# Third attention of a two-layer decoder: rows further ahead, another order in a step, later divisions, and the keys turned in two places by two engines

## The chip, the cores and the metric

One core of a Trainium2 chip runs the whole kernel, one launch. The metric is device time in microseconds (us). TensorE is PE, VectorE is DVE, ScalarE is ACT, GpSimd is POOL, and SyncE (SP) issues most of the DMAs.

## What is computed

The reference is a post-norm decoder of two layers on x of 4 x 256 tokens of 256 features: a gated slot attention, a state-space block, a mixture of 64 experts, then a linear attention, a cross attention over the context with rotary positions (here the third attention), and a ternary feed-forward. The part that the change touches is the cross attention:

```python
q = (x @ Wq).reshape(b, n, 32, 8)
k, v = jnp.split(ctx @ Wkv, 2, axis=-1)      # each reshaped to (b, 256, 32, 8)
q = apply_axial_rope(q, pos_map)
k = apply_axial_rope(k, ctx_pos_map)
logits = jnp.einsum('bqhd,bkhd->bhqk', q, k) * scale
w = jax.nn.softmax(logits, axis=-1)
attn = jnp.einsum('bhqk,bkhd->bqhd', w, v)
return attn.reshape(b, n, 256) @ Wout + bout
```

## The kernel before, in words

Each engine has its own hand-written instruction stream; semaphores join them, so the order in which Python emits the calls is the order of each engine.

**Keys.** The 32 heads are taken as 16 pairs (XPAIRS). The rotated keys of all 1024 context tokens lie token by token in `k_st`, each head as a slot of 64 bf16 columns (six slots of split parts, three for the shift, the rest zero). They are turned to head by token in `ksT`: per pair, 8 transposes on TensorE into one PSUM bank (L939 to L945) and one copy on ScalarE (L1547 to L1549). This runs while GpSimd gathers the experts' rows back from DRAM (L1285 to L1290, 48 indirect DMAs over 8 buffers) and VectorE accumulates them (L2018 to L2026). Later comes the linear attention with its output product (`project_att(0)`, L1012), a layer norm, `turn_x(3)` (L1015) and the query product (L1017 to L1023).

**Units.** The third attention works in four groups (XGROUPS) of four pairs; a group has 16 items (a batch and a pair) in 8 steps of two items, 32 steps in all. Two bank pairs of PSUM (4 and 5, 6 and 7) are handed in turn to "units", in the order of the list UNITS (L66 to L85): `rows` r (the logits of one batch and pair, whose maxima VectorE takes, L1043 and L2113), `shift` g (the negated maxima of a group turned to rows, L1055 and L2129), `divide` n (numerators and denominators sorted by `sort_heads`, L1090, divided on VectorE, L2133) and one `total`. A unit's TensorE work waits until the unit two places ahead of it is free (`unit_banks`, L1036); TensorE, VectorE and the list follow one order.

**Shift.** When the 16 row units of a group are done, VectorE splits the negated maxima into three bf16 parts (`split_shift`, L2119), TensorE turns them (`turn_shift`), VectorE copies them out (`keep_shift`), and SP stores them to DRAM and loads them into three partitions of `qsT` (L588 to L595). The first `columns` of the group waits for that load (L1066).

**A step** (`attend`, L1101) is, on TensorE: the `columns` of two items (logits of keys by queries, already shifted, over three PSUM banks, so the second waits for an exponential of the first, L1068), the `values` of the two items before (L1077), then two `rows` units of later groups, then what the step has of divisions or shift. ScalarE takes the exponentials (`probs`, L1585) and after every second step copies the values out of bank 2 into `att_raw` (`keep_raw`, L1590), of which there are four buffers; a buffer is free once its division has been sorted. Divisions 2g stand in the fifth step of group g, divisions 2g + 1 in the first step of the next group, the last behind the loop. Before the loop, 22 rows units are done (L1125 to L1130, 16 + AHEAD), with the turning of the queries and the first shift among them. Behind the loop the output product `project_att(1)` (L1138) waits for the last unit; VectorE then adds its tiles in `add_att(1)` (L2081). VectorE's own work on the ternary weights (`size_of`, `ternary_step`, L2143 to L2160) stands in the last two groups.

The wait that a change of the order meets first, in `unit_banks` and `columns`:

```python
k = UNIT[kind, n]
if k >= 2:
    pe.wait_ge(unit_free, k - 1)
return 4 + 2 * (k % 2)
...
if b == 0:
    pe.wait_ge(shifted, 32 * (g + 1))
if u >= 2:
    pe.wait_ge(prob_ready, u - 1)
```

Of the kernel before, what the change touches and what calls it, by code (L numbers as in the profile page):

```python
# [16 lines left out]
P = 128  # L17
# [43 lines left out]
ITEMS = B * GP  # L61
STEPS = ITEMS // 2

AHEAD = 6
COL_BANKS = (0, 1, 3)
UNITS = []  # L66
for r in range(16 + AHEAD):
    UNITS.append(("rows", r))
    if r == 17:
        UNITS.append(("shift", 0))  # L70
for g in range(XGROUPS):
    for st in range(STEPS):
        for r in (16 * (g + 1) + AHEAD + 2 * st, 16 * (g + 1) + AHEAD + 2 * st + 1):
            if r < B * XPAIRS:
                UNITS.append(("rows", r))
        if st == 0 and g:
            UNITS.append(("divide", 2 * g - 1))
        if st == 1 and g == XGROUPS - 1:
            UNITS.append(("total", 0))
        if st == 4:  # L80
            UNITS.append(("divide", 2 * g))
        if st == 5 and g + 1 < XGROUPS:
            UNITS.append(("shift", g + 1))
UNITS.append(("divide", 2 * XGROUPS - 1))
UNIT = {u: k for k, u in enumerate(UNITS)}  # L85

# [13 lines left out]
def build(nc, a, out):  # L100

    with ExitStack() as ctx:
# [334 lines left out]
        heads_turned = sem("heads_turned")  # L437
        qsT_copied = sem("qsT_copied")
        ksT_copied = sem("ksT_copied")
        unit_ready = sem("unit_ready")  # L440
        unit_free = sem("unit_free")
        shifted = sem("shifted")
# [158 lines left out]
        def _(pe):  # L601
# [336 lines left out]
            pe.wait_ge(stacked, 6)  # L938
            for n in range(XPAIRS):  # L939
                if n >= 4:  # L940
                    pe.wait_ge(ksT_copied, n - 3)
                for t in range(TILES):
                    last = nc.tensor.transpose(bank(n % 4).bitcast(BF16)[:, t * P:(t + 1) * P],
                                               k_st[:, t, 2 * n:2 * n + 2, :].rearrange("p a b -> p (a b)"), ident_bf[:])
                last.then_inc(heads_turned, 1)  # L945

            pe.wait_ge(ksT_copied, XPAIRS)
            turn_x(2)
            copy_x_wait(2)
            pe.wait_ge(layer_loaded, 240)  # L950
# [48 lines left out]
            def project_att(n, w):  # L999
                for t in range(TILES):  # L1000
# [9 lines left out]
            pe.wait_ge(kv_masked, B * KD)  # L1010
            turn_att(l_out)
            project_att(0, l_wo)  # L1012


            turn_x(3)  # L1015
            copy_x_wait(3)
            for b in range(B):  # L1017
                for t in range(2):
                    for k in range(KD):
                        c = (2 * b + t) * P  # L1020
                        last = mm(ps[:, 4 + b, t * 256:(t + 1) * 256], xT[:, k, c:c + P], x_wq[:, k, :], start=(k == 0),
                                  stop=(k == KD - 1))
                last.then_inc(xproj_ready, 1)  # L1023
# [66 lines left out]
            def sort_heads(n):  # L1090

                pe.wait_ge(raw_copied, 2 * n + 2)
                first = unit_banks("divide", n)
                for part_of in range(2):
                    for o in range(2):
                        half = slice(P // 2 * o, P // 2 * (o + 1))
                        last = mm(ps[half, first + part_of, 0:256], head_sel[:, P // 2 * part_of:P // 2 * (part_of + 1)],
                                  att_raw[:, (2 * n + o) % 4, :], start=True, stop=True)
                last.then_inc(unit_ready, 1)

            def attend(g):  # L1101
                for st in range(STEPS):
                    for it in (2 * st + 2, 2 * st + 3):
                        if it < ITEMS:
                            columns(g, it)
                        elif g + 1 < XGROUPS:
                            columns(g + 1, it - ITEMS)
                    values(g, st)
                    for r in (16 * (g + 1) + AHEAD + 2 * st, 16 * (g + 1) + AHEAD + 2 * st + 1):
                        if r < B * XPAIRS:  # L1110
                            rows(r)
                    if st == 0 and g:
                        sort_heads(2 * g - 1)
                    if st == 1 and g == XGROUPS - 1:
                        pe.wait_ge(ternary, 2)
                        first = unit_banks("total", 0)
                        mm(ps[:, first, 0:2], ones[:, 0:P], f_sum[:], start=True, stop=True).then_inc(unit_ready, 1)
                    if st == 4:
                        sort_heads(2 * g)
                    if st == 5 and g + 1 < XGROUPS:  # L1120
                        turn_shift(g + 1)

            turn_q(0)
            turn_q(1)
            for r in range(16 + AHEAD):  # L1125
# [5 lines left out]
            pe.wait_ge(qsT_copied, XPAIRS)  # L1131
            columns(0, 0)
            columns(0, 1)
            for g in range(XGROUPS):
                attend(g)
# [179 lines left out]
        def _(act):  # L1315
# [122 lines left out]
                step(i, False)  # L1438
            step(PAIRS - 1, True)

            def norm_scale(n):

                nc.scalar.preload_act_table_set("natural_log_exp_and_others")
                act.wait_ge(ln_moments, n + 1)
# [95 lines left out]
            def hqT_of(t):  # L1540
# [2 lines left out]
                    act.wait_ge(f_out_ready, t - 1)  # L1543
                f(hid_q[:, 2 + t % 2], ps[:, 4 + t % 2, :].bitcast(BF16), ACT.Copy).then_inc(hqT_copied, 1)

            act.wait_ge(combined, B)
            for n in range(XPAIRS):  # L1547
                act.wait_ge(heads_turned, n + 1)
                f(ksT[:, n], bank(n % 4).bitcast(BF16), ACT.Copy).then_inc(ksT_copied, 1)  # L1549

            norm_scale(2)
            copy_xT(2)
# [11 lines left out]
                      ACT.Copy).then_inc(xT_copied, 1)  # L1564

            copy_attT(0)
            norm_scale(3)
            copy_xT(3)

            for j in range(3):  # L1570
                for half in range(2):
# [18 lines left out]

            def keep_raw(b):
                act.wait_ge(pv_ready, 2 * (b + 1) + 2)
                if b >= 4:
                    act.wait_ge(unit_ready, UNIT["divide", b // 2 - 2] + 1)
                f(att_raw[:, b % 4], bank(2, 0, 256), ACT.Copy).then_inc(raw_copied, 1)

            for n in range(XGROUPS * ITEMS):
                probs(n)
# [29 lines left out]
        def _(dve):  # L1628
# [533 lines left out]
            for r in range(16 + AHEAD):  # L2162
                maximum(r)
                if r == 15:
                    split_shift(0)
                if r == 17:
                    keep_shift(0)
            for g in range(XGROUPS):
                for st in range(STEPS):
                    for r in (16 * (g + 1) + AHEAD + 2 * st, 16 * (g + 1) + AHEAD + 2 * st + 1):  # L2170
                        if r < B * XPAIRS:
                            maximum(r)
                    if st == 0 and g:
                        divide(2 * g - 1)
                    if g == XGROUPS - 1 and 1 <= st <= 3:
                        ternary_step(st - 1)
                    if st == 4:
                        if g + 1 < XGROUPS:
                            split_shift(g + 1)
                        divide(2 * g)  # L2180
                    if st == 5 and g + 1 < XGROUPS:
                        keep_shift(g + 1)
                    if g == XGROUPS - 2 and st >= 6:
                        size_of((f_in, f_out)[st - 6], st - 6)
            divide(2 * XGROUPS - 1)
            add_att(1)
            norm(4)
# [102 lines left out]
```

## Time and profile before

| | us |
|---|---|
| median of 3 runs | 1125.86 (1124.64 to 1127.08) |
| the profiled execution | 1123.75 |
| its span | 1121.9 |
| TensorE busy | 898.2 (80%) |
| VectorE busy | 787.1 (70%) |
| ScalarE busy | 495.8 (44%) |
| GpSimd busy | 388.5 (35%) |
| mean granted clock of TensorE | 0.902 |

The profiled execution is one more run of the same program, with the hardware profiler on; positions below are microseconds from its first instruction. Of the stages that the change touches, the gathers run from about 739 to 806, the output product of the linear attention from 846 to 857, the rows ahead from 883 to 910, the loop from 910.5 to 1045.5 and the last output product from there to 1054.

### The profile page before, as it was taken

How to read it: one execution, taken by the hardware profiler on the slowest of the kernel's cores; microseconds unless marked ns; L12 is line 12 of the kernel's file. 1: busy time of each engine (PE TensorE's matmuls, PEld its weight loads, DVE VectorE, ACT ScalarE, POOL GpSimd, SP SyncE). 2: the span in 40 equal slices, each digit the busy share in tenths (PEclk: the TensorE clock that was granted, in tenths of full speed). 3: DMA queues.
4: the chain of work that ended last, by engine and by line, in shares of the span. 5: the costliest groups of instructions: out<-in, count | busy, mean ns of one | idle time of the engine just before them, and what ended most of it. 6: DMA issues, size and time to landing. Idle time of an engine off the chain costs nothing.

```text
span 1121.9 us, 15874 instructions
## 1 busy us (share of the span) xinstructions
PE 898.2 (80%) x5207; PEld 575.1 (51%) x5211; DVE 787.1 (70%) x1419; ACT 495.8 (44%) x916; POOL 388.5 (35%) x274
## 2 busy tenths in 40 slices
PE   7699999999999999767899989950297556676584
PEld 2366665656666565546677766640166322232342
DVE  6578888887878787879355566534578866766666
ACT  3544444454444445243433334560122644556364
POOL 2335555647382828620244333347401000001000
PEclk9789999999999999888799999995599767978887
DMA  4802121111112111043299989943200100000001
GB/s 166 286 21 73 61 81 56 61 56 61 62 55 70 50 52 57 1 139 107 92 286 316 310 258 301 269 92 103 66 0 1 76 4 4 5 1 5 1 1 37
DMA packets 53700, 105.04 MB, mean 94 GB/s; under 512 B 8369, under 2 KB 26169, under 8 KB 53145
## 3 DMA queue, kind: packets, MB, share of 16 engines
q1 hardware_dynamic: 47897, 88.76, 24.2%
q0 software_dynamic: 5760, 15.74, 5.6%
q8 instruction: 23, 0.38, 0.1%
q14 instruction: 20, 0.16, 0.0%
HBM read 87.34 MB, written 17.14 MB: 93 GB/s over the span
## 4 chain that ended last, share of the span: by engine, by line
PE 44%; DVE 26%; issue 8%; DMA 7%; ACT 6%; POOL 6%; SPq 2%; DVEq 0%; POOLq 0%; ACTq 0%
PE ps L662 5%; PE ps L838 4%; PE ps L747 4%; POOL key_part L1288 4%; PE ps L627 3%; PE ps L850 3%; DVE row_max L2116 3%; PE ps L1086 3%; DMA y_dram<-y_out 2%; PE ps L617 2%; DVE state L1666 2%; PE ps L1072 2%; ACT probT L1317 2%; DMA w_dn<-in_w_dn 2%; PE ps L675 1%
## 5 line engine op out<-in xcount | busy, mean ns | idle before, releaser
L1209 POOL TENSOR_TENSOR state<-state,c_row 128x1024 f32<-128x1024 f32 x32 | 77.3, 2415 | 182.4 <-DVE state L1666 99.8
L662 PE MATMUL ps<-w_vg,xT 128*128 128x512 f32 x256 | 118.7, 607 | 8.6 <-DVE th L1690 8.6
L1260 POOL DMA_INDIRECT xg<-x_dram,tok_of x68 | 65.8, 968 | 150.0 <-PE ps L896 99.8
L2116 DVE TENSOR_REDUCE row_max<-ps 128x4 f32<-128x1024 f32 x64 | 74.7, 1218 | 37.2 <-PE ps L1051 37.1
L1317 ACT ACTIVATE probT<-ps 128x512 f32<-128x512 f32 x128 | 69.5, 594 | 62.9 <-PE ps L1072 62.7
L838 PE MATMUL ps<-w_gv,xgT 128*128 128x352 f32 (+1 forms) x272 | 90.9, 479 | 1.3 <-DVE y_out L1986 1.3
L1202 POOL TENSOR_TENSOR drive<-du,b_row 128x1024 f32<-128x1024 f32 x32 | 90.3, 2822 | 0.2
L617 PE MATMUL ps<-xT,w_qks 128*128 128x512 f32 x192 | 84.9, 592 | 0.0
L1677 DVE TENSOR_TENSOR aT<-ps,tri 128x768 f32<-128x768 f32 x64 | 60.0, 956 | 34.9 <-PE ps L627 34.5
L1666 DVE TENSOR_TENSOR_SCAN state<-decay,drive 128x1024 f32<-128x1024 f32 x32 | 83.9, 2626 | 0.0
L662 PEld LDWEIGHTS ps<-w_vg,xT 128*128 128x128 f32 x256 | 47.2, 194 | 57.6 <-issue 45.4
L1212 POOL TENSOR_TENSOR y<-y,state 128x1024 f32<-128x1024 f32 x32 | 75.5, 2359 | 2.5
L850 PE MATMUL ps<-w_dn,hidT 88*128 88x256 f32 (+1 forms) x272 | 70.1, 380 | 0.0
L1306 POOL COPY v_cols<-x_v 128x64 f32 x32 | 9.7, 305 | 165.0 <-PE ps L1086 149.4
L808 PE MATMUL ps<-ident,xres 128*128 128x128 f32 x64 | 13.8, 400 | 65.3 <-DVE xres L1831 65.3
L1986 DVE TENSOR_SCALAR y_out<-ps 128x256 f32<-128x256 f32 x68 | 28.9, 425 | 52.5 <-PE ps L850 32.8
L838 PEld LDWEIGHTS ps<-w_gv,xgT 128*128 128x128 f32 x272 | 50.8, 197 | 26.0 <-issue 4.3
L747 PE MATMUL ps<-w_o,oT 128*128 128x256 f32 x256 | 60.9, 386 | 0.9 <-DVE xres L1750 0.9
L1072 PE MATMUL ps<-k_st,ksT 64*128 64x256 bf16 x256 | 29.0, 310 | 34.1 <-ACT probT L1317 23.7
L1317 ACT ACTIVATE v<-ps 128x256 f32<-128x256 f32 x64 | 24.4, 381 | 71.4 <-PE ps L662 71.2
L617 PEld LDWEIGHTS ps<-xT,w_qks 128*128 128x128 f32 x192 | 35.4, 190 | 39.3 <-issue 37.6
L1288 POOL DMA_INDIRECT key_part<-y_dram,slot_idx x48 | 45.4, 946 | 25.4 <-issue 13.7
(293 smaller groups left out, 2014.4 us busy)
## 6 DMA issues: line engine op xcount, KB each, us to landing
w_gv<-in_w_gv SPq DMA_DIRECT2D x68, 352.0 KB
w_dn<-in_w_dn SPq DMA_DIRECT2D x68, 176.0 KB
y_dram<-y_out SPq DMA_DIRECT2D x68, 128.0 KB, 7.0
b_row<-x_dbl_dram SPq DMA_DIRECT2D x16, 512.0 KB, 3.5
c_row<-x_dbl_dram SPq DMA_DIRECT2D x16, 512.0 KB, 4.7
y_dram<-blank SPq DMA_DIRECT2D x4, 1408.0 KB, 12.9
w_vg<-in_wvg SPq DMA_DIRECT2D x8, 512.0 KB, 3.3
w_qks<-in_wqks SPq DMA_DIRECT2D x8, 384.0 KB, 3.0
```

The costliest lines, as they stand in the source:

```text
L617: last = mm(bank(PJ + n % 2), w_qks[:, k, part * P:(part + 1) * P], xT[:, k, half * 512:(half + 1) * 512], start=(k == 0), stop=(k == KD - 1))
L662: last = mm(bank(PJ + t % 2), xT[:, k, t * P:(t + 1) * P], w_vg[:, k, :], start=(k == 0), stop=(k == KD - 1))
L747: last = mm(ps[:, X + b % 2, 256 * t:256 * t + 256], oT[:, h, c:c + P], w_o[:, h, :], start=(h == 0), stop=(h == 1))
L838: last = mm(ps[:, j, 0:2 * F], x_of(k), w(k), start=(k == 0), stop=(k == KD - 1))
L850: last = mm(ps[:, bk, 256:512], hidT[:, j, f * P:(f + 1) * P], w(f), start=(f == 0), stop=(f == 1))
L1202: G.tensor_tensor(drive[:, n % 2], du[:, e], b_row[:, j], ALU.mult).then_inc(drive_ready, 1)
L1209: G.tensor_tensor(state[:, n % 2], state[:, n % 2], c_row[:, j], ALU.mult).then_inc(read_out, 1)
L1212: G.tensor_tensor(y[:, e], y[:, e], state[:, n % 2], ALU.add).then_inc(y_added, 1)
L1288: G.indirect_dma_start(yg[:, n % 8, :], None, y_dram, bass.IndirectOffsetOnAxis(ap=slot_idx[:, n // TOPK, n % TOPK:n % TOPK + 1], axis=0)) ...
L1317: return nc.scalar.activation(out, in_, func, **kw)
L1666: V.tensor_tensor_scan(state[:, n % 2], decay[:, n % 2], drive[:, n % 2], 0.0, ALU.mult, ALU.add).then_inc(scanned, 1)
L2116: V.tensor_reduce(row_max4[:, g, :, 8 * i + 2 * b:8 * i + 2 * b + 2], src, AX.X, ALU.max).then_inc(unit_free, 1)
```

## The change

1. The loop is indexed by one step number s from 0 to 31. LEAD = 26 rows units come before it instead of 22; step s has two more from row 26 + 2s on, one fewer from step 17, so that step 16 and step 19 have one and the steps from 20 none.
2. In a step TensorE now does the first columns, the rows, the second columns, the values, and then shift, total or division. The first two columns of all stand among the last two rows of the lead.
3. The shift of groups 1, 2 and 3 is turned in steps 3, 11 and 20 (before: the sixth steps of groups 0, 1 and 2, that is 5, 13 and 21). Its maxima are split as soon as the sixteenth row of the group is done.
4. Divisions 0 to 6 stand in steps 16, 20, 21, 22, 23, 28 and 30 (before: 4, 8, 12, 16, 20, 24 and 28); the last still behind the loop. `att_raw` has 8 buffers instead of 4. The weights' sums stand in steps 24 and 25, the total in 26, the ternary steps in 26 to 28.
5. The last output product does its first four tiles once division 6 is free, the other four after the last division.
6. Keys: 12 are turned at the gathers over 8 banks, the even ones copied by ScalarE, the odd ones by VectorE ahead of its accumulations. The other four are turned behind `project_att(0)` into banks 4 to 7 and copied by ScalarE, one ahead of the layer norm's scale, two behind it, one behind the copies of x. Each batch of the query product waits for the key that had its bank.

```diff
-AHEAD = 6
+EARLY_KEYS = 12
+RAW = 8
+LEAD = 26
+SHIFT_AT = {3: 1, 11: 2, 20: 3}
+DIVIDE_AT = {16: 0, 20: 1, 21: 2, 22: 3, 23: 4, 28: 5, 30: 6}
+TOTAL_AT = 26
+def rows_of(s):
+    first, end = (LEAD + 2 * n - (n > 16) for n in (s, s + 1))
+    return range(min(first, ROWS), min(end, ROWS))
...
-        att_raw = sb("att_raw", [P, 4, 256])
+        att_raw = sb("att_raw", [P, RAW, 256])
...
+            for n in range(EARLY_KEYS):
+                if n >= 8 and n % 2 == 0:
+                    pe.wait_ge(ksT_copied, (n - 8) // 2 + 1)
+                elif n >= 8:
+                    pe.wait_ge(keys_moved, (n - 9) // 2 + 1)
+                turn_key(n, n % 8)
...
             project_att(0, l_wo)
-
+            for n in range(EARLY_KEYS, XPAIRS):
+                turn_key(n, 4 + n - EARLY_KEYS)
             turn_x(3)
             copy_x_wait(3)
             for b in range(B):
+                pe.wait_ge(ksT_copied, EARLY_KEYS // 2 + b + 1)
...
+            def attend(s):
+                g, st = s // STEPS, s % STEPS
+                columns_ahead(s, 2 * st + 2)
+                for r in rows_of(s):
+                    rows(r)
+                columns_ahead(s, 2 * st + 3)
+                values(g, st)
+                if s in SHIFT_AT:
+                    turn_shift(SHIFT_AT[s])
...
+                if s in DIVIDE_AT:
+                    sort_heads(DIVIDE_AT[s])
...
-            for r in range(16 + AHEAD):
+            for r in range(LEAD):
+                if r == LEAD - 2:
+                    pe.wait_ge(qsT_copied, XPAIRS)
+                    columns(0, 0)
+                if r == LEAD - 1:
+                    columns(0, 1)
                 rows(r)
...
             sort_heads(2 * XGROUPS - 1)
+            pe.wait_ge(unit_free, UNIT["divide", 2 * XGROUPS - 2] + 1)
+            project_att(1, x_wo, range(4))
             pe.wait_ge(unit_free, len(UNITS))
-            project_att(1, x_wo)
+            project_att(1, x_wo, range(4, TILES))
...
+            norm_table()
+            copy_key(EARLY_KEYS, 4)
+            norm_scale(3, True)
+            copy_key(EARLY_KEYS + 1, 5)
+            copy_key(EARLY_KEYS + 2, 6)
             copy_xT(3)
+            copy_key(EARLY_KEYS + 3, 7)
...
-                if b >= 4:
-                    act.wait_ge(unit_ready, UNIT["divide", b // 2 - 2] + 1)
+                if b >= RAW:
+                    act.wait_ge(unit_ready, UNIT["divide", (b - RAW) // 2] + 1)
...
+            dve.wait_ge(combined, B)
+            for n in range(1, EARLY_KEYS, 2):
+                dve.wait_ge(heads_turned, n + 1)
+                V.tensor_copy(ksT[:, n], bank(n % 8).bitcast(BF16)).then_inc(keys_moved, 1)
...
+            for s in range(XGROUPS * STEPS):
+                for r in rows_of(s):
+                    row_maxima(r)
+                if s in SHIFT_AT:
+                    keep_shift(SHIFT_AT[s])
+                if s == TOTAL_AT - 2:
+                    size_of(f_in, 0)
+                if s == TOTAL_AT - 1:
+                    size_of(f_out, 1)
+                if TOTAL_AT <= s < TOTAL_AT + 3:
+                    ternary_step(s - TOTAL_AT)
+                if s in DIVIDE_AT:
+                    divide(DIVIDE_AT[s])
             divide(2 * XGROUPS - 1)
```

## Rows read from the trace of the kernel before

**Rows 1.** Busy time by engine in the loop: us, busy (instructions), PEclk, DMA share, GB/s

```profile
910.50:1045.50 135.00, 89.90 (x1012) 36.57 (x1012) 85.58 (x91) 76.09 (x145) 8.01 (x30) 0.83 0.01 3
```

**Rows 2.** Waits of TensorE in the loop: total us, times, longest us

```profile
PE ps L1072 <- DMA k_st<-shift_dram: 10.4, 4, 3.7
```

**Rows 3.** Timeline of TensorE, one step with rows: start, us, what, idle before

```profile
921.02 0.38 PE L1072 MATMUL ps<-k_st,ksT 64*128 64x256 bf16 x4
922.10 0.39 PE L1072 MATMUL ps<-k_st,ksT 64*128 64x256 bf16 x4 [0.69 <-ACT probT L1317]
922.42 1.07 PE L1086 MATMUL ps<-probT,v_cols 128*32 128x256 f32 x16
923.42 0.61 PE L1051 MATMUL ps<-ksT,k_st 64*128 64x256 bf16 x8
923.87 0.38 PE L1072 MATMUL ps<-k_st,ksT 64*128 64x256 bf16 x4
```

**Rows 4.** Timeline of TensorE, first columns of two steps without rows

```profile
1026.76 0.39 PE L1072 MATMUL ps<-k_st,ksT 64*128 64x256 bf16 x4
...
1029.17 0.39 PE L1072 MATMUL ps<-k_st,ksT 64*128 64x256 bf16 x4
```

**Rows 5.** Timeline of TensorE, three of the four columns that waited for the shift

```profile
910.52 0.61 PE L1072 MATMUL ps<-k_st,ksT 64*128 64x256 bf16 x4 [1.55 <-DMA k_st<-shift_dram]
...
942.98 0.61 PE L1072 MATMUL ps<-k_st,ksT 64*128 64x256 bf16 x4 [2.12 <-DMA k_st<-shift_dram]
...
979.73 0.39 PE L1072 MATMUL ps<-k_st,ksT 64*128 64x256 bf16 x4 [3.02 <-DMA k_st<-shift_dram]
```

**Rows 6.** Busy time by engine in a window behind the third of them

```profile
981.00:993.00 12.00, 9.74 (x72) 3.56 (x71) 5.71 (x5) 4.35 (x9) 0.47 (x2) 0.50 0.01 1
```

**Rows 7.** Timeline of TensorE at the lower clock, start of the loop

```profile
911.92 0.61 PE L1072 MATMUL ps<-k_st,ksT 64*128 64x256 bf16 x4 [0.78 <-ACT probT L1317]
...
915.23 1.93 PE L1086 MATMUL ps<-probT,v_cols 128*32 128x256 f32 x16
917.09 1.03 PE L1051 MATMUL ps<-ksT,k_st 64*128 64x256 bf16 x8
917.92 0.64 PE L1072 MATMUL ps<-k_st,ksT 64*128 64x256 bf16 x4
```

**Rows 8.** Groups of instructions at the gathers: count, busy us, mean ns, idle before

```profile
L1288 POOL DMA_INDIRECT key_part<-y_dram,slot_idx x48 | 45.4, 946 | 25.4 <-issue 13.7 <-DMA y_dram<-y_out 11.0 <-DVE xres L2023 0.6
L2023 DVE SCALAR_TENSOR_TENSOR xres<-key_part,pick_w,xres 128x256 f32<-128x256 f32 x48 | 23.2, 484 | 37.0 <-DMA key_part<-y_dram,slot_idx 36.6
L1317 ACT ACTIVATE ksT<-ps 128x1024 bf16<-128x1024 bf16 x16 | 14.8, 1100 | 0.8 <-PE ps L943 0.8
```

**Rows 9.** Timeline of VectorE: maxima of rows 18 to 21, and a shift's copy

```profile
905.86 4.62 DVE L2116 TENSOR_REDUCE row_max<-ps 128x4 f32<-128x1024 f32 x4 [0.54 <-PE ps L1051]
...
937.75 0.34 DVE L2131 COPY shT<-ps 64x384 bf16<-64x384 bf16 x1
```

**Rows 10.** Timeline of GpSimd, one gather of the experts' loop

```profile
682.71 1.24 POOL L1260 DMA_INDIRECT xg<-x_dram,tok_of  x1 [0.31 <-issue]
```

**Rows 11.** Timeline of TensorE behind the linear attention's output product

```profile
856.98 3.27 PE L808 MATMUL ps<-ident,xres 128*128 128x128 f32 x15 [3.68 <-DVE xres L1831]
```

**Rows 12.** Groups of VectorE's instructions in the third attention

```profile
L2116 DVE TENSOR_REDUCE row_max<-ps 128x4 f32<-128x1024 f32 x64 | 74.7, 1218 | 37.2 <-PE ps L1051 37.1
...
L2123 DVE SCALAR_TENSOR_TENSOR row_max<-row_max,shift 128x64 f32<-128x64 f32 x4 | 0.9, 225 | 0.1
```

**Rows 13.** Timeline of TensorE, end of the loop and the output product

```profile
1041.65 1.08 PE L1097 MATMUL ps<-att_raw,head_sel 128*64 128x256 f32 x8 [0.50 <-ACT att_raw L1317]
1045.49 8.58 PE L1006 MATMUL ps<-x_wo,xT 128*128 128x256 f32 x32 [2.75 <-DVE xT L2139]
```

**Rows 14.** Timeline of VectorE, its first two sums of the output product

```profile
1047.61 0.42 DVE L2085 TENSOR_TENSOR xres<-xres,ps 128x256 f32<-128x256 f32 x1 [2.17 <-PE ps L1006]
...
1048.93 0.42 DVE L2085 TENSOR_TENSOR xres<-xres,ps 128x256 f32<-128x256 f32 x1 [0.23 <-PE ps L1006]
```

More of the change, by code:

```diff
@@ L70 @@
         UNITS.append(("shift", 0))
[L71 to L83, printed above, removed]
+for step_n in range(XGROUPS * STEPS):
+    for r in rows_of(step_n):
+        UNITS.append(("rows", r))
+    if step_n in SHIFT_AT:
+        UNITS.append(("shift", SHIFT_AT[step_n]))
+    if step_n == TOTAL_AT:
+        UNITS.append(("total", 0))
+    if step_n in DIVIDE_AT:
+        UNITS.append(("divide", DIVIDE_AT[step_n]))
 UNITS.append(("divide", 2 * XGROUPS - 1))
@@ L936, in _, with turn_key @@
             pe.wait_ge(xgT_copied, at(used, NJ, NJ))
[L938 to L941, printed above, removed]
+            def turn_key(n, bk):
                 for t in range(TILES):
-                    last = nc.tensor.transpose(bank(n % 4).bitcast(BF16)[:, t * P:(t + 1) * P],
+                    last = nc.tensor.transpose(bank(bk).bitcast(BF16)[:, t * P:(t + 1) * P],
                                                k_st[:, t, 2 * n:2 * n + 2, :].rearrange("p a b -> p (a b)"), ident_bf[:])
                 last.then_inc(heads_turned, 1)
-            pe.wait_ge(ksT_copied, XPAIRS)
+            pe.wait_ge(stacked, 6)
+            for n in range(EARLY_KEYS):
[4 more added lines that the diff above has]
+                turn_key(n, n % 8)
+            pe.wait_ge(ksT_copied, EARLY_KEYS // 2)
+            pe.wait_ge(keys_moved, EARLY_KEYS // 2)
             turn_x(2)
@@ L997, in turn_att, with project_att @@
                     last.then_inc(x_turned, 1)
-            def project_att(n, w):
-                for t in range(TILES):
+            def project_att(n, w, tiles=range(TILES)):
+                for t in tiles:
                     if n == 0:
@@ L1097, in sort_heads @@
                         last = mm(ps[half, first + part_of, 0:256], head_sel[:, P // 2 * part_of:P // 2 * (part_of + 1)],
-                                  att_raw[:, (2 * n + o) % 4, :], start=True, stop=True)
+                                  att_raw[:, (2 * n + o) % RAW, :], start=True, stop=True)
                 last.then_inc(unit_ready, 1)
[L1101 to L1121, printed above, removed]
@@ new lines, in columns_ahead @@
+            def columns_ahead(s, it):
+                n = s // STEPS * ITEMS + it
+                if n < XGROUPS * ITEMS:
+                    columns(n // ITEMS, n % ITEMS)
+            def attend(s):
[7 more added lines that the diff above has]
+                    turn_shift(SHIFT_AT[s])
+                if s == TOTAL_AT:
+                    pe.wait_ge(ternary, 2)
+                    first = unit_banks("total", 0)
+                    mm(ps[:, first, 0:2], ones[:, 0:P], f_sum[:], start=True, stop=True).then_inc(unit_ready, 1)
+                if s in DIVIDE_AT:
+                    sort_heads(DIVIDE_AT[s])
@@ L1123, in _ @@
             turn_q(0)
             turn_q(1)
-            for r in range(16 + AHEAD):
+            for r in range(LEAD):
+                if r == LEAD - 2:
[3 more added lines that the diff above has]
+                    columns(0, 1)
                 rows(r)
@@ L1130, in _ @@
                     turn_shift(0)
[L1131 to L1135, printed above, removed]
+            for s in range(XGROUPS * STEPS):
+                attend(s)
             sort_heads(2 * XGROUPS - 1)
+            pe.wait_ge(unit_free, UNIT["divide", 2 * XGROUPS - 2] + 1)
+            project_att(1, x_wo, range(4))
             pe.wait_ge(unit_free, len(UNITS))
-            project_att(1, x_wo)
+            project_att(1, x_wo, range(4, TILES))
             turn_x(4)
@@ L1439, in _, with norm_table, norm_scale @@
             step(PAIRS - 1, True)
-            def norm_scale(n):
+            def norm_table():
                 nc.scalar.preload_act_table_set("natural_log_exp_and_others")
+            def norm_scale(n, loaded=False):
+                if not loaded:
+                    norm_table()
                 act.wait_ge(ln_moments, n + 1)
@@ L1544, in hqT_of, with copy_key @@
                 f(hid_q[:, 2 + t % 2], ps[:, 4 + t % 2, :].bitcast(BF16), ACT.Copy).then_inc(hqT_copied, 1)
+            def copy_key(n, bk):
+                act.wait_ge(heads_turned, n + 1)
+                f(ksT[:, n], bank(bk).bitcast(BF16), ACT.Copy).then_inc(ksT_copied, 1)
             act.wait_ge(combined, B)
-            for n in range(XPAIRS):
-                act.wait_ge(heads_turned, n + 1)
-                f(ksT[:, n], bank(n % 4).bitcast(BF16), ACT.Copy).then_inc(ksT_copied, 1)
+            for n in range(0, EARLY_KEYS, 2):
+                copy_key(n, n % 8)
             norm_scale(2)
@@ L1592, in keep_raw @@
                 act.wait_ge(pv_ready, 2 * (b + 1) + 2)
-                if b >= 4:
-                    act.wait_ge(unit_ready, UNIT["divide", b // 2 - 2] + 1)
-                f(att_raw[:, b % 4], bank(2, 0, 256), ACT.Copy).then_inc(raw_copied, 1)
+                if b >= RAW:
+                    act.wait_ge(unit_ready, UNIT["divide", (b - RAW) // 2] + 1)
+                f(att_raw[:, b % RAW], bank(2, 0, 256), ACT.Copy).then_inc(raw_copied, 1)
             for n in range(XGROUPS * ITEMS):
@@ L2160, in ternary_step, with row_maxima @@
                 V.tensor_scalar(q[:], w[:], -1.0, None, ALU.max).then_inc(ternary, 1)
-            for r in range(16 + AHEAD):
+            def row_maxima(r):
                 maximum(r)
-                if r == 15:
-                    split_shift(0)
+                if r % 16 == 15:
+                    split_shift(r // 16)
+            for r in range(LEAD):
+                row_maxima(r)
                 if r == 17:
                     keep_shift(0)
[L2168 to L2184, printed above, removed]
+            for s in range(XGROUPS * STEPS):
+                for r in rows_of(s):
+                    row_maxima(r)
+                if s in SHIFT_AT:
[8 more added lines that the diff above has]
+                    divide(DIVIDE_AT[s])
             divide(2 * XGROUPS - 1)
```

4 lines of the change are left out of this document (3 added, 1 removed).

## The prediction

> **What bounds the kernel now.** I read the windows first. In the third attention's loop, from the first column product to the last division, TensorE is the busiest engine, yet it has 89.9 of 135.0 us, VectorE 85.6, ScalarE 76.1, and the mean granted clock is 0.83 [rows 1]: nobody is full, so the loop is lost in waits. One of TensorE's waits is the shift coming back from DRAM, 10.4 us in 4 pieces [rows 2]. Then I read one step in the timeline. I call C the column products of one pair of heads, V the values, R the rows of one unit, S the sorting of heads ahead of a division. At full clock the order is C, C, V, R, R. The second C starts 1.08 us after the first, of which 0.69 is waiting for an exponential; V takes 1.00 to the next start, two R 0.45; the step lasts 2.85 [rows 3]. Without rows it lasts 2.41 [rows 4]: the two R lie beside nothing, while the 0.69 wait stands empty. Last comes the clock. A C waits 3.02 us for the shift [rows 5], and soon behind it a window of 12 us stands at 0.50, the lower of the two levels (1.2 of 2.4 GHz) [rows 6]. At that level V takes 1.86 instead of 1.00, two R 0.83, and a C 0.61 instead of 0.39 [rows 5, 7]. The gathers are another stage: GpSimd issues 48 at a mean of 946 ns, while the key copies have 14.8 us of ScalarE [rows 8].
>
> **The keys.** Twelve keys are turned at the gathers and copied in turn by ScalarE and VectorE, six each, where ScalarE had 16. None of it is on GpSimd's chain of gathers, so finishing earlier gains nothing. VectorE's six copies now stand ahead of its accumulations. Bounds for one copy: 0.34 (the turned shift's, about a third as wide [rows 9]) and 0.92 (ScalarE's 14.8/16 [rows 8]), so 2 to 5.5 us. The first accumulation may come a microsecond or two late, but one takes 0.48 against a gather each 0.95 and more [rows 8], so VectorE catches up within a few gathers, before the eighth, where the buffers come round. Could the copies slow the gathers themselves? Some four gathers lie beside them. Bounds: one earlier gather took 1.24 [rows 10], 0.30 over that mean, so 1.2 in all; the other end is nothing, and a gain is excluded, as that chain does not depend on the copies. I take nothing, since the 48 gathers run beside VectorE's accumulations at a mean of 946.
> The four late keys need 4 x 8 transposes on TensorE after the second attention's output product, where it waits 3.68 us for the norm [rows 11]; eight of them as two C (0.39 for four wider ones) make 0.8, so 3.1 in all at most, inside the wait. Their ScalarE copies (0.92 each) lie in the same wait, two of them just ahead of the copies of xT. Bounds 0 to +1.0 (one copy in front of xT); I take 0, because the norm's eight passes on VectorE cover both. The last query product waits for the fourth copy, which comes behind xT's, with three products still in front of it.
>
> **Rows ahead and the new order.** Now 26 rows lie ahead, not 22, and a step is C, R, R, C, V. Two more units come before the first C: rows 18 to 21 end at 910.48 on VectorE [rows 9], and row 23 needs 21's banks, so the first C moves from 910.52 [rows 5] to about 911.1. From there C, R, C, R fill TensorE at half clock; VectorE at 1.15 a row (4.62/4 [rows 9]) paces up to row 27 at 915.2; C (about 0.54 to the next start) and V (1.0 to 1.86) follow, and step 1 begins at 917.2 to 918.1. I take 917.8, 7.3 after 910.52.
> A row step: C, two R (0.45) inside the 1.08, C at 1.08, V at 1.41, next at **2.41**, as without rows. VectorE must follow: two maxima take about 2.35 (64 at 1218 ns [rows 12], slightly overlapping: four in 4.62 [rows 9]); the second R of the next step then waits until 0.80 and ends at 1.03, before 1.08. It fits with 0.05 to spare, so VectorE's extras show:
> a) Steps 1 to 19: 19 x 2.41 = 45.8.
> b) The two shift turns in steps 3 and 11: four small operations of 0.23 ahead of one [rows 12], its copy 0.34, and the turn taking a bank pair from the rows. Followed through the ring of two bank pairs, the turn's step is 0.66 longer, the next two 0.28 and 0.18: 2 x 1.1 = 2.2.
> c) Division 0, the only one among the rows, in step 16: S costs 1.0 (1.08 busy, as V's 1.07 takes 1.00), and VectorE is done 3.84 after S starts [rows 13], so row 60, two units on, waits until 2.9 of step 17 instead of 0.8: 2.0. Together 3.0.
> d) Steps 20 to 30 without rows: 11 x 2.41 = 26.5; six S 6.0; one turn and the total, a C each at most, 0.6; the total waiting for the two sums of weights, which now queue behind division 4, an estimated 0.2. 33.3.
> e) From the last V, 1.07 and a wait of 0.50 to S, and 3.84 to the end of the last division [rows 13]: 5.4.
> Start and a to e: 7.3 + 45.8 + 2.2 + 3.0 + 33.3 + 5.4 = 97.0, where there were 134.9 (910.52 to 1045.44).
> **The shift's transfers.** From the copy of the turned shift (937.75 [rows 9]) to the C that waits for it (942.98 [rows 5]) are 5.23 us. The turns of steps 3 and 11 are needed by steps 7 and 15, and some 7 us lie between (steps 4 to 6). The third is in step 20, needed by step 23, with 7.5 between, three S among them. So the three waits inside the loop (10.4 less the first 1.55) go, with the half clock behind them. SP's queue has nothing else in it. Next late is VectorE.
> **ScalarE.** Eight raw buffers let the divisions be late; the copy of unit 8 waits for S 0, which stands a step before it. ScalarE's exponentials, 76.1 us over 32 steps [rows 1], are 2.38 a step, within 2.41.
> **Clock.** It held at the upper level at 2.85 a step with 0.69 idle; the new step leaves 0.3 idle, and at half clock none (C 0.54 and two R 0.83 reach past the exponential). I allow one fall after the 2 us wait of step 17: one row step at half, 0.54 + 0.83 + 0.54 + 1.86 = 3.77, so 1.4.
> The Trainium skill (TensorE: Matmul & The Clock Gate, section "A second HAM failure mode: psum-queue depth-cycling") says that frequent small idles between groups of matmuls, from cycling through PSUM banks, can make the clock swing to and fro. By that, these bank waits speak against the change; the trace shows it only in part, as the steps of 2.85 with 0.69 idle ran at full clock. What it would give here is rival 2.
> **Output product.** Its first four tiles need division 6 only, and run beside division 7. Before, TensorE began at 1045.49 [rows 13] and VectorE's first sum came at 1047.61 with 0.23 more lost on the second [rows 14]; now it stands right behind the division: 2.4 saved. Bounds: 0 if those tiles come late, 2.4 if not; I take 2.4, as division 6 is done when S 7 is.
> **Sum.** 134.9 - 97.0 - 1.4 + 2.4 = 38.9. The profiled execution took 1123.75 (1121.9 of span), 2.1 below the median of the runs shown and below their lowest. 1123.75 - 38.9 = 1084.9; half of that offset put back gives **1086**.
>
> **Rivals.**
> 1. VectorE paces the row steps: 0.05 to spare is little, and an R that waits keeps the C behind it in TensorE's queue. Steps stay at 2.85: 19 x 0.44 = 8.4, time 1094. For it: VectorE's 85.6 us. Against it: two maxima in 2.35.
> 2. The clock falls at each remaining wait (steps 3, 11, 17) and stays down three row steps: 9 x 1.36 = 12.2, time 1098. For it: the 12 us at 0.50 [rows 6]. Against it: the waits left are shorter than 3.02, and half-clock steps are now dense.
> 3. The transfers are not hidden, so the change doesn't do what it says: two waits of 2 and a fall behind each, 4 + 8 = 12, time 1098. Against it: 1.6 to spare.
> 4. Slower: the clock never comes up. Half-clock steps without rows take 1.40 (C to C) + 0.54 + 1.86 = 3.80 [rows 5, 7]: 19 x 3.77 + 2.2 + 3.9 + 11 x 3.80 + 6 x 1.9 + 1 + 7.2 + 7.6 = 146.7, 11.8 more than before, less 2.4 at the end: 1133. It decides from some 28 of 31 steps at half. Against it: steps without rows, the least dense, ran at full clock [rows 4].
>
> **How the numbers follow.** Forecast 0.68 (its own range 1080 to 1092: the start, the fall, the product's and the keys' bounds), rival 1 0.15, rival 2 0.08, rival 3 0.05, rival 4 0.02, better than the forecast's range 0.02. The range 1080 to 1098 reaches to rivals 1 to 3. Beyond 0.2%, about what a measurement of this kernel can tell from no change, all but rival 4 and some mixtures is faster: 0.97 faster, 0.01 same, 0.02 slower.
>
> **What would show it.** Right: no C waits for the shift's transfer inside the loop; row steps of 2.41; a loop of some 97 us at a mean clock over 0.95; one R waiting 2 us after the first division; the output product starting before the last division ends; the gathers' stage as long as before. Wrong: row steps near 2.85 (rival 1), V at 1.9 for many steps (2, 4), C waiting for the transfer (3), or the stages from the gathers to the first rows over 1 us longer.

## The result and the profile after

| | before | after |
|---|---|---|
| median of 10 runs | 1125.94 us (1119.49 to 1131.35) | 1087.71 us (1082.40 to 1090.16) |
| the profiled execution | 1123.75 | 1084.3 |
| its span | 1121.9 | 1082.5 |

The ratio is 0.966, with a 95% interval of 0.9635 to 0.9686: faster by 38.2 us in the medians, by 39.4 in the two profiled executions. The forecast was 1086, from 1080 to 1098.

**The loop.** The window view of the loop of after, from the first C to VectorE's first sum of the output product (us, then busy time of PE, PEld, DVE, ACT, POOL, then clock, DMA share, GB/s):

```profile
909.30:1007.05 97.75, 80.54 (x1019) 36.17 (x1015) 84.62 (x91) 75.11 (x145) 7.67 (x30) 0.96 0.02 4
```

Against [rows 1], VectorE and ScalarE have what they had; TensorE is busy for 9 us less, though 2.6 us of the output product are in this window: its mean clock is 0.96 instead of 0.83 (7.7 us of the loop at the lower level, all ahead of step 2, where there were 48.3). The rest of the gain is idle time. The waits of TensorE in that window (total us, times, longest us):

```profile
PE ps L1091 <- ACT probT L1339: 9.2, 14, 0.8
PE ps L1070 <- DVE row_max L2155: 3.3, 8, 0.5
PE ps L1070 <- DVE xT L2178: 2.3, 1, 2.3
PE ps L1078 <- DVE row_max L2155: 0.7, 2, 0.4
```

No C waits for the shift any more (10.4 us in [rows 2]). The longest wait left is one of 2.3 for a division. The timeline of TensorE, one step with rows (start, us, what):

```profile
939.66 0.39 PE L1091 MATMUL ps<-k_st,ksT 64*128 64x256 bf16 x4
939.89 0.91 PE L1070 MATMUL ps<-ksT,k_st 64*128 64x256 bf16 x8
940.74 0.39 PE L1091 MATMUL ps<-k_st,ksT 64*128 64x256 bf16 x4
941.07 1.07 PE L1105 MATMUL ps<-probT,v_cols 128*32 128x256 f32 x16
942.07 0.39 PE L1091 MATMUL ps<-k_st,ksT 64*128 64x256 bf16 x4
```

C, two R, C, V: the second C still starts 1.08 after the first, as in [rows 3], but the rows fill the gap, and the step lasts 2.41 as the step without rows did [rows 4].

The one division among the rows, in TensorE's timeline (idle time before an instruction in brackets) and then in VectorE's:

```profile
958.03 1.08 PE L1116 MATMUL ps<-att_raw,head_sel 128*64 128x256 f32 x8
959.05 0.39 PE L1091 MATMUL ps<-k_st,ksT 64*128 64x256 bf16 x4
959.28 0.38 PE L1070 MATMUL ps<-ksT,k_st 64*128 64x256 bf16 x4
961.96 0.40 PE L1070 MATMUL ps<-ksT,k_st 64*128 64x256 bf16 x4 [2.30 <-DVE xT L2178]
...
963.51 0.39 PE L1091 MATMUL ps<-k_st,ksT 64*128 64x256 bf16 x4
```

```profile
959.16 1.76 DVE L2174 RECIPROCAL x_den<-ps 128x256 f32<-128x256 f32 x1 [1.75 <-PE ps L1116]
960.96 0.86 DVE L2178 TENSOR_TENSOR xT<-ps,x_den 64x256 f32<-64x256 f32 x2
```

The second R needs the bank pair of the division, so it stands until VectorE has divided, 3.8 us after S began; everything behind it in TensorE's queue stands too. At the R's 0.40 (not 0.61) one sees that the clock held here.

**Output product.** TensorE's timeline at the end of the loop, and VectorE's:

```profile
1003.16 1.08 PE L1116 MATMUL ps<-att_raw,head_sel 128*64 128x256 f32 x8 [0.50 <-ACT att_raw L1339]
1004.41 7.25 PE L1023 MATMUL ps<-x_wo,xT 128*128 128x256 f32 x32 [0.17 <-DVE xT L2178]
```

```profile
1006.17 0.86 DVE L2178 TENSOR_TENSOR xT<-ps,x_den 64x256 f32<-64x256 f32 x2
1007.07 0.42 DVE L2124 TENSOR_TENSOR xres<-xres,ps 128x256 f32<-128x256 f32 x1
```

TensorE is in the product while VectorE still divides; the first sum follows the last division without the 2.17 of [rows 14].

**Keys.** The groups of the gathers' stage (count, busy us, mean ns, idle before; the window opens at 738, behind the first of VectorE's six copies):

```profile
L1310 POOL DMA_INDIRECT key_part<-y_dram,slot_idx x48 | 45.6, 950 | 24.5 <-issue 13.4 <-DMA y_dram<-y_out 10.2 <-DVE xres L2062 0.9
L2055 DVE COPY ksT<-ps 128x1024 bf16<-128x1024 bf16 x5 | 3.5, 692 | 0.9 <-PE ps L951 0.8
```

The gathers keep their mean (950 ns, 946 in [rows 8]); a copy takes VectorE 0.69.

**Where the span went.** First maximum of the first row to the end of the last division: 162.1 us before (883.30 to 1045.44), 125.4 after (881.60 to 1007.03), -36.7. From there to the last statistics of the output product: 10.4 before, 7.9 after, -2.5. Ahead of the first maximum -1.7 and behind the last statistics +1.4; these two are looked at below.

### The profile page after: what moved, and what is told of

It reads as the page before. It is cut to its first block, busy times and chain, and to the rows that moved or that the text cites. A ratio compares the mean times of both kernels' runs of the same rounds, so it can differ in the third digit from the quotient of the medians.

```text
span 1082.5 us, 15873 instructions
## 1 busy us (share of the span) xinstructions
PE 883.0 (82%) x5207; PEld 571.1 (53%) x5211; DVE 790.7 (73%) x1425; ACT 489.3 (45%) x910; POOL 387.9 (36%) x274
## 4 chain that ended last, share of the span: by engine, by line
PE 44%; DVE 29%; issue 8%; POOL 6%; ACT 6%; DMA 5%; SPq 2%; DVEq 0%; POOLq 0%; ACTq 0%
PE ps L673 5%; PE ps L849 5%; DVE row_max L2155 4%; PE ps L758 4%; PE ps L861 4%; POOL key_part L1310 4%; PE ps L638 4%; DMA y_dram<-y_out 3%; PE ps L628 2%; DVE state L1700 2%; PE ps L1105 2%; PE ps L686 2%; DVE on L1773 1%; DVE ss L1766 1%; DVE aT L1711 1%
## 5 line engine op out<-in xcount | busy, mean ns | idle before, releaser
L1724 DVE SCALAR_TENSOR_TENSOR th<-th,ps 128x256 f32<-128x256 f32 x64 | 26.6, 415 | 39.4 <-ACT th L1339 38.4
```

## The experiments

One measure is used throughout, the **loop stage**: from the start of the first C to VectorE's first sum of the output product. It is 137.1 us before (910.52 to 1047.61) and 97.7 after (909.34 to 1007.07). The stages ahead of it vary from execution to execution: in the profiles of this study the first gather came anywhere from 737.4 to 749.6 us, with nothing altered ahead of it. A loop stage is read from the one profiled execution of each run; it repeats to 0.1 us where the clock does the same, so it tells apart what the times can't. Times are medians; ratios are to the kernel before, with 95% intervals.

| run | edit | loop stage, us | time, us | ratio |
|---|---|---|---|---|
| e2_old_order | order C, C, V, R, R | 106.1 | 1097.0 | 0.9734 (0.9678 to 0.9789) |
| e3_early_divisions | divisions as before | 106.8 | 1096.7 | 0.9745 (0.9702 to 0.9787) |
| e4_late_shift | shift turned as before | 109.2 | 1096.45 | 0.9738 (0.9695 to 0.9782) |
| e5_product_whole | product whole | 100.4 | 1089.67 | 0.9674 (0.9647 to 0.9701) |
| e1_keys_one_place | keys as before | 97.6 | 1086.02 | 0.964 (0.9614 to 0.9665) |
| e7_order_alone | before, new order only | 124.2 | 1112.91 | 0.9865 (0.9835 to 0.9896) |
| e6_nine_buffers | division 0 behind the rows | 96.0 | 1083.39 | 0.9632 (0.9598 to 0.9666) |
| e8_split_gpsimd | and splits on GpSimd | 94.4 | 1085.4 | 0.962 (0.9594 to 0.9645) |
| e9_changed_again | none | 97.7 | 1085.74 | 0.9638 (0.9609 to 0.9668) |
| e10_both_again | as e8 | 94.4 | 1081.09 | 0.9591 (0.9567 to 0.9615) |

**The old order in a step.**

```diff
                 columns_ahead(s, 2 * st + 2)
-                for r in rows_of(s):
-                    rows(r)
                 columns_ahead(s, 2 * st + 3)
                 values(g, st)
+                for r in rows_of(s):
+                    rows(r)
```

> The changed kernel with the steps of the loop in the old order (C, C, V, R, R); rows ahead, shifts, divisions and keys stay as changed. My theory: the second C waits 0.69 us for an exponential with nothing in its place, and the two R stand behind V, so each of the 19 steps with rows takes 2.85 us instead of some 2.43: about +8 us, 1096, at a loop clock as high as after. Rival 1: VectorE or the banks pace the rows anyway, steps stay at 2.4 to 2.5, 1088. Rival 2: with the 0.69 idle in every step the clock falls behind the waits that are left, loop clock under 0.95 and more than +12, over 1100.

The loop stage grew by 8.4 us, the time by 9. The timeline of TensorE, a step with rows:

```profile
950.23 0.38 PE L1091 MATMUL ps<-k_st,ksT 64*128 64x256 bf16 x4
951.31 0.39 PE L1091 MATMUL ps<-k_st,ksT 64*128 64x256 bf16 x4 [0.69 <-ACT probT L1339]
951.63 1.07 PE L1105 MATMUL ps<-probT,v_cols 128*32 128x256 f32 x16
952.63 0.61 PE L1070 MATMUL ps<-ksT,k_st 64*128 64x256 bf16 x8
953.08 0.38 PE L1091 MATMUL ps<-k_st,ksT 64*128 64x256 bf16 x4
```

The 0.69 is back, and the step is 2.85. The clock of the loop is 0.96 as after, so rival 2 is out, and so is rival 1: VectorE keeps up with 2.41. Not every step gave 0.44: the steps of the turns grew by 1.75 (4.86 for 3.11), the step behind division 0 shrank by 1.2 (3.24 for 4.46), as the rows come later in a step.

**Divisions where they stood.**

```diff
-DIVIDE_AT = {16: 0, 20: 1, 21: 2, 22: 3, 23: 4, 28: 5, 30: 6}
+DIVIDE_AT = {4: 0, 8: 1, 12: 2, 16: 3, 20: 4, 24: 5, 28: 6}
```

> The changed kernel with divisions 0 to 6 in steps 4, 8, 12, 16, 20, 24, 28, where they stood before; eight raw buffers and all else as changed. My theory: a division among the rows costs the sorting (1.0 us, which it costs anywhere) and a wait of about 2.0 of the second R of the next step, against one R 0.34 and a sorting 1.2 in the old order; three more divisions are among the rows: 3 x 2.05 = +6 us, 1094. Rival 1: the divisions are hidden wherever they stand, 1088. Rival 2: each such wait also lets the clock fall for some steps, 4 us each: 6 + 12, about 1106, loop clock under 0.95.

The loop stage grew by 9.0, between my 6 and rival 2's 18. There are four waits of 2.3 for a division instead of one; behind two of them, in steps 5 and 17, the clock fell, behind the other two it did not. TensorE's timeline, the R that waited in step 5, the V and the next C, and the R that waited in step 9:

```profile
935.22 0.61 PE L1070 MATMUL ps<-ksT,k_st 64*128 64x256 bf16 x4 [2.29 <-DVE xT L2178]
935.60 0.66 PE L1091 MATMUL ps<-k_st,ksT 64*128 64x256 bf16 x4
936.19 1.93 PE L1105 MATMUL ps<-probT,v_cols 128*32 128x256 f32 x16
938.05 0.61 PE L1091 MATMUL ps<-k_st,ksT 64*128 64x256 bf16 x4
...
949.61 0.40 PE L1070 MATMUL ps<-ksT,k_st 64*128 64x256 bf16 x4 [2.29 <-DVE xT L2178]
```

Where it fell, the step was 5.73 instead of 4.45 and the next 0.2 longer: 1.5 us a fall, and only one step long. Three waits at 2.05 and two falls at 1.5 make 9.2.

**The shift turned where it was.**

```diff
-SHIFT_AT = {3: 1, 11: 2, 20: 3}
+SHIFT_AT = {5: 1, 13: 2, 21: 3}
```

> The changed kernel with the shifts of groups 1, 2 and 3 turned in steps 5, 13 and 21, as before; 26 rows ahead, order and divisions as changed. From the turn to the landed transfer are about 6.4 us (1.2 to the end of the copy, 5.2 to the C in the trace of before); a step of 2.7 (3.4 with a sorting, and one sorting more, for the third) lies between. My theory, as in the prediction: C waits 3.4, 3.4 and 1.7 us and the clock falls behind each for about three steps at 1.36 more, 8.5 + 12 = +20 us, 1108, loop clock about 0.88. Rival 1: the denser order holds the clock, so the waits alone count, +8.5, 1096, loop clock over 0.95. Rival 2: the transfers are hidden even so, 1088.

The wait is back, 7.1 us in three pieces (3.36, 3.18 and 0.52), and the loop stage is 11.4 longer, so 4.3 went to the lower clock: between my 12 and rival 1's nothing, nearer to the rival. Of the 4.3, 1.2 are in steps 17 and 18, behind the wait of 2.30 for division 0 and not behind a shift. The waits view, and the window behind the longest of them:

```profile
PE ps L1091 <- DMA k_st<-shift_dram: 7.1, 3, 3.4
```

```profile
938.50:943.50 5.00, 4.63 (x41) 2.07 (x43) 2.36 (x2) 2.73 (x6) 0.24 (x1) 0.50 0.00 0
```

Half clock for these 5 us, two steps of 3.80 and 3.07; the whole stretch at 0.50 lasts from 938.1 to 944.9. Before, the 12 us of [rows 6] were at 0.50 behind a wait of 3.02, in a stretch from 980.1 to 997.2.

**The output product whole.**

```diff
-            pe.wait_ge(unit_free, UNIT["divide", 2 * XGROUPS - 2] + 1)
-            project_att(1, x_wo, range(4))
             pe.wait_ge(unit_free, len(UNITS))
-            project_att(1, x_wo, range(4, TILES))
+            project_att(1, x_wo)
```

> The changed kernel with the last output product whole behind the last division. My theory: TensorE then starts when the last division ends and VectorE's first sum waits 2.2 us more, with 0.2 on the second: from the first C to the last statistics of the product +2.4, time 1090.1. Rival 1: the earlier end of the product only lengthens TensorE's wait for the norm and so half-clock work behind it; undoing the split then costs 1 or less, 1088.5. Rival 2: nothing, 1087.7.

From the last S to the last statistics 14.3 us where after has 11.8: +2.5. The time is 2.0 more, with intervals that overlap. VectorE's timeline, end of the last division and the first two sums:

```profile
1012.37 0.86 DVE L2176 TENSOR_TENSOR xT<-ps,x_den 64x256 f32<-64x256 f32 x2
1014.45 0.42 DVE L2122 TENSOR_TENSOR xres<-xres,ps 128x256 f32<-128x256 f32 x1 [1.23 <-PE ps L1023]
...
1016.06 0.42 DVE L2122 TENSOR_TENSOR xres<-xres,ps 128x256 f32<-128x256 f32 x1 [0.51 <-PE ps L1023]
```

What follows the statistics took 67.5 us here and 67.6 after, so rival 1 is out. The loop of this run is that of after, yet its clock fell behind division 0: step 17 took 5.75, 1.5 us of the longer loop stage with the step behind it.

**The keys as before** (16 turned at the gathers over four banks, ScalarE alone copies):

```diff
-            for n in range(EARLY_KEYS):
+            for n in range(XPAIRS):
...
-            for n in range(EARLY_KEYS, XPAIRS):
-                turn_key(n, 4 + n - EARLY_KEYS)
...
-                V.tensor_copy(ksT[:, n], bank(n % 8).bitcast(BF16)).then_inc(keys_moved, 1)
```

> The changed kernel with the keys as before: 16 turned at the gathers over 4 banks, all copied by ScalarE, none at the output product. My theory, as in the prediction: the keys are beside other work in both places, so nothing, 1087.7; the stage from the first gather of the results to the norm behind them 62.7 to 62.9 us as in both traces. Rival 1: the change of the keys cost something (VectorE's copies ahead of the accumulations, late copies at the norm, a lower clock in the linear attention's first product), so undoing it gains 1 to 2, 1086. Rival 2: it gained, so undoing it loses 1 to 2, 1089.

1086.02 us, and the interval overlaps that of after: no difference. By stages: from the first gather to the norm's shift on VectorE (0.6 behind the point that the expectation counts to) 63.3 us in the three profiles with the old keys and 63.4 to 63.6 in the nine with the new, so the new way costs 0.2 there. From the first gather to the first maximum it is 141.8 to 146.0 with the old and 141.1 to 143.5 with the new: within this spread no cost of the whole can be told.

**The new order alone**, on the kernel before:

```diff
+                        if it % 2 == 0:
+                            for r in (16 * (g + 1) + AHEAD + 2 * st, 16 * (g + 1) + AHEAD + 2 * st + 1):
+                                if r < B * XPAIRS:
+                                    rows(r)
                     values(g, st)
-                    for r in (16 * (g + 1) + AHEAD + 2 * st, 16 * (g + 1) + AHEAD + 2 * st + 1):
-                        if r < B * XPAIRS:
-                            rows(r)
```

> The kernel before with the new order in a step alone (C, R, R, C, V); 22 rows ahead, shifts in steps 5, 13 and 21, divisions, keys and output product as before. My theory: the parts need each other. The steps with rows get 0.4 shorter at full clock, some 8 to 9 us, but the waits for the shift stay (10 us or more) with half clock behind them, and five divisions among the rows now make a row wait 2 us each where they cost about 1.5: 1115 to 1122, loop clock under 0.92. Rival 1: the order alone keeps the clock up as in the changed kernel, the loop is 115 us or less, 1100 to 1107. Rival 2: the order alone loses as much at the divisions as it gains in the steps, 1124 to 1128.

The loop stage shrank by 12.9, the time by 14: a little more than expected, and apart from rivals 1 and 2. TensorE's waits in the loop, then three of the kernel before, then the loop's window here:

```profile
PE ps L1072 <- DMA k_st<-shift_dram: 11.2, 4, 3.6
PE ps L1051 <- DVE xT L2140: 9.9, 4, 2.7
PE ps L1072 <- ACT probT L1318: 9.6, 15, 0.8
```

```profile
PE ps L1072 <- ACT probT L1317: 23.7, 33, 0.8
PE ps L1097 <- DVE row_max L2116: 5.6, 5, 1.2
PE ps L1051 <- DVE xT L2139: 1.7, 2, 0.8
```

```profile
917.90:1042.10 124.20, 90.23 (x1016) 38.98 (x1017) 85.56 (x91) 75.68 (x145) 7.33 (x30) 0.84 0.02 4
```

The order does little for the mean clock (0.84, 0.83 in [rows 1]) and nothing for the shift. It gains at the exponentials, 9.6 us of waiting where there were 23.7, and it moves the price of the divisions: rows waited for them 1.7 us in all before, 9.9 now, while the sortings (L1097), which waited 5.6 for maxima before, no longer wait. That the order needs the late divisions is not shown: it gave 12.9 here, and taking it back from the changed kernel cost 8.4.

**Division 0 behind the rows**, which takes a ninth raw buffer:

```diff
-RAW = 8
+RAW = 9
...
-DIVIDE_AT = {16: 0, 20: 1, 21: 2, 22: 3, 23: 4, 28: 5, 30: 6}
+DIVIDE_AT = {19: 0, 20: 1, 21: 2, 22: 3, 23: 4, 28: 5, 30: 6}
...
-    first, end = (LEAD + 2 * n - (n > 16) for n in (s, s + 1))
+    first, end = (LEAD + 2 * n for n in (s, s + 1))
```

> The changed kernel with nine raw buffers, so that division 0 moves from step 16 to step 19 behind the last row; rows come two a step up to step 18 and none from step 19. My theory: the wait of 2.3 us for division 0's result in step 17 goes, the sorting stays: -2.0 us, 1085.7, row steps 16 to 18 of 2.4 to 2.5. Rival 1: the wait only moves, to ScalarE's copy of raw values or to the sorting of division 1 in step 20, 1087.7. Rival 2: two rows in step 16 make VectorE the pace from there, -1, 1086.7.

Steps 16 to 18 take 2.50, 2.41 and 2.41, the wait is gone and the loop stage is 1.7 shorter; 0.4 came back in step 20, 3.93 instead of 3.56, which now has a division right behind that of step 19.

**The splits on GpSimd**, on top of that:

```diff
-                    split_shift(r // 16)
+                    if r == 15:
+                        split_shift(0)
...
+                pool_then(G.tensor_scalar(row_max[:, c], row_max[:, c], -1.0, None, ALU.mult))
+                pool_then(G.tensor_copy(shift[:, g % 2, 0], row_max[:, c]))
+                pool_then(G.tensor_tensor(row_max[:, c], row_max[:, c], shift[:, g % 2, 0], ALU.subtract))
+                pool_then(G.tensor_copy(shift[:, g % 2, 1], row_max[:, c]))
+                G.tensor_tensor(shift[:, g % 2, 2], row_max[:, c], shift[:, g % 2, 1],
+                                ALU.subtract).then_inc(shift_split, 1)
```

> The kernel with nine raw buffers and division 0 in step 19, and besides the splitting of the shifts of groups 1 to 3 done by GpSimd (five small operations on SBUF, behind the placing of values) where VectorE did four; the turns stay in steps 3, 11 and 20. My theory: the steps of the turns (3.1 us, then twice 2.7) are long because VectorE's four small operations delay the maxima and so the rows; without them the three steps take some 2.5, 2.5 and 2.4, a gain of 0.8 to 1.2 at each of two turns: -2 us, from the first C to the first sum of the output product 94.2 where it was 96.0, time 1081.5. Rival 1: the turn itself is what costs, since it takes a bank pair and its copy stands among the maxima: 96.0 stays, 1083.4. Rival 2: GpSimd needs longer than a step, so that the turn waits for it and the transfer comes late: 97 or more, 1084.5 or more.

The three steps are 2.77, 2.41 and 2.46 instead of 3.09, 2.67 and 2.68, the loop stage 1.6 shorter: my theory, with 0.3 left in the step of the turn. The time does not show it: 1085.4 here and 1083.39 with nine buffers alone, with intervals that overlap. GpSimd's timeline in the second of the two runs of this kernel, first and last operation of the second group's split:

```profile
931.24 0.38 POOL L1344 TENSOR_SCALAR row_max<-row_max 128x64 f32<-128x64 f32 x1 [0.27 <-DVE row_max L2176]
...
932.70 0.31 POOL L1348 TENSOR_TENSOR shift<-row_max,shift 128x64 bf16<-128x64 f32 x1
```

They are done 1.8 us after they begin, before the turn at 933.06. The group of VectorE's maxima in the loop, of this run and then of after:

```profile
L2176 DVE TENSOR_REDUCE row_max<-ps 128x4 f32<-128x1024 f32 x42 | 49.0, 1219 | 3.6 <-PE ps L1071 2.4
```

```profile
L2155 DVE TENSOR_REDUCE row_max<-ps 128x4 f32<-128x1024 f32 x42 | 49.1, 1219 | 3.3 <-PE ps L1070 2.4
```

GpSimd's work beside the maxima cost them nothing. The means (1219 ns in both) say little, as two maxima run beside each of two splits; but in this run these four took 1225, 1216, 1225 and 1216 ns, and the maxima of after 1214 to 1226. The Trainium skill (SBUF — State Buffer, "Who interferes with whom") says that reductions on trn2 never contend with GpSimd for the shared ports; these four agree.

**Once more, side by side.**

> The changed kernel once more, unaltered, on the same chip as the next run. From the first C to the first sum of the output product 97.6 to 97.8 us where the clock holds behind division 0, 99 to 99.3 where it falls for one step there (step 17 of 5.75 instead of 4.46); time 1087 to 1088.5. If the stages ahead of the third attention vary as they did, the first gather of the results comes anywhere from 737 to 746 us.

> Nine raw buffers and the splitting by GpSimd once more, beside the changed kernel. From the first C to the first sum 94.2 to 94.5 us, 3.3 to 4.8 less than the changed kernel, whatever comes ahead of it; time 3 to 4 us below it, 1083 to 1085. If the two gains are lost outside the loop, the times are within 1 us of each other.

Loop stages 97.7 and 94.4, as before; the times 1085.74 and 1081.09, both below what was expected and 4.6 apart, with intervals that overlap by a little. The 3.3 us of the loop are measured; that the whole kernel gains them rests on both pairs of medians pointing the same way (2.3 and 4.6). By its loop stage it is the fastest version of this study.

## Why the prediction was right, and where its terms were off

- **Start, 7.3 us.** 7.5: the first C is 0.5 later from the first maximum (27.74, 27.22 before), where 0.6 were allowed, and step 1 begins 6.98 behind it. What the four more rows ahead are worth was not tested alone.
- **a), 19 steps of 2.41.** Right as the step's length; a few took 2.50, 0.6 in all. In those the second C comes 1.17 instead of 1.08 after the first; why was not followed up.
- **b), 2.2 for the turns of steps 3 and 11.** 2.5 (3.11, 2.67 and 2.68, twice). That VectorE's four small operations are the main cause is shown by e8: without them a turn costs 0.4 instead of 1.2.
- **c), 3.0 for division 0.** 3.2, with a wait of 2.30 where 2.0 were worked out.
- **d) and e), 33.3 and 5.4.** 33.25 and 5.5.
- **The clock's fall, 1.4.** It did not happen in the profiled execution, nor in e1 and e9; it did in e5, with the same loop, and cost 1.5. As a forecast of one execution it missed; the tenths by which the start, a), b) and c) were too small, 1.3 together, hid that in the sum: the start to e) came to 98.2 us, where 97.0 and 1.4 were forecast.
- **Output product, 2.4.** 2.5, and e5 shows it by taking the split away.
- **Keys, nothing.** 0.2 at the gathers and nothing that can be told behind them, by e1. The late keys took 1.95 of the 3.1 allowed.
- **The shift's transfers.** Hidden as worked out; e4 shows that their place in the step order is what hides them. That the half clock stood behind these waits fits two of the three: in the kernel before, the clock was at 0.50 from 939.2 on, while the C of [rows 5] at 942.98 began to wait at 940.9. Ahead of that fall lie a division and a turn, with waits of 1.20, 0.85 and 0.86. So that fall did not come from the shift's wait.
- **Rivals.** Rival 1's price for steps of 2.85 was 8.4, and e2, which made such steps, measured 8.4; with the new order they did not come. The equality is luck in part: of e2's steps, the two with turns grew by 1.75 each and the one behind division 0 shrank by 1.2. Rivals 2 and 3 priced a fall at three row steps (4 us); e3 and e4 showed one to two (1.5 to 2). By the Trainium skill (TensorE: Matmul & The Clock Gate, "A second HAM failure mode: psum-queue depth-cycling") frequent small idles between groups of matmuls, from cycling through PSUM banks, can make the clock swing; the trace of after does not bear it out for these: 14 waits of up to 0.8 for exponentials and 8 of up to 0.5 for banks stand in a loop at 0.96, whose clock stays up from 917.1 to its end.
- **The stages outside.** The -1.7 ahead of the first maximum and the +1.4 behind the last statistics were in no term. Neither is the change's: the first gather alone comes within a spread of 12 us, and what follows the last statistics took 66.1 us before, 67.5 in e7 with the same code, and 66.5 to 68.2 in the runs with the code of after.

## What to carry to other kernels

When no engine is full, read one step of the loop for the gap that another stage's work fits into, and ask which ring of buffers that work goes through: whatever holds a place in the ring for long (here a division of 3.8 us in a ring of two) must leave the steps that use it. Parts of such a change are not a sum: the order alone gave 12.9 of 39.4 us and cost 8.4 when it was taken back, the divisions 9.0, the shift 11.4. And where executions differ by more than the effect, measure a stage between two events that the edit brackets.

## What the runs showed of the hardware

The same wait had two outcomes. TensorE waited 2.29 to 2.30 us for a division with the same work on both sides once each in after, e1, e5 and e9 and four times in e3: in five of the eight the clock stayed at its upper level, in three (e5, and steps 5 and 17 of e3) it fell to the lower for one step. A ninth, of 2.30 in step 17 of e4, where the clock had come up from another fall at 968.8, had a fall behind it too (0.50 from 975.7 to 979.1). How long a fall lasted differed as well: 6.8 us in e4 behind a wait of 3.36 (938.1 to 944.9), 17.1 us in the kernel before behind one of 3.02 (980.1 to 997.2). What decides between these outcomes is not shown.
